# Rewriting the expert stage of a four-stage kernel: transposed first product, and the row normalisation moved from VectorE to ScalarE

## The edit

The first product swaps its operands: 128 columns of the expert's matrix are the stationary side and the 128 tokens the moving side, in 48 matmuls of 128 columns, where there were 12 of 512. Its result is already transposed, so the two transposes of the hidden tile and the copies `hut` out of PSUM go; the second product runs one step earlier and `ps_y`, `sg`, `h`, `hh`, `hl` have two buffers each. VectorE no longer computes `xn`; it computes one number per row, `offset_x` = -mean * rs, and ScalarE computes `xn` = rs * x + offset_x as the last operation of its step. The FP4 chunk of a step is q+3 (VectorE and ScalarE) and q+2 (GpSimd), where it was q+2, q+1 and q+1; GpSimd's subtraction `w_lo` comes first in its step, behind `xl`. The hardware loop, the copies of index columns that it needed, and the last two steps go. VectorE makes all four `c_lo`, where GpSimd made one, and ScalarE reads that context once, not twice.

```diff
@@ stage1 @@
-    sg = work[:, 0:D]
-    hu = work[:, D:2 * D]
-    xout = work[:, 2 * D:4 * D].rearrange("p (b d) -> p b d", b=2)
-    hut = work[:, 4 * D:5 * D]
-    huh = work[:, 5 * D:5 * D + D // 2].bitcast(BF16)
-    hul = work[:, 5 * D + D // 2:6 * D].bitcast(F16)
+    sg = work[:, 0:2 * D].rearrange("p (b d) -> p b d", b=2)
+    h = work[:, 2 * D:4 * D].rearrange("p (b d) -> p b d", b=2)
+    xout = work[:, 4 * D:6 * D].rearrange("p (b d) -> p b d", b=2)
+    hh = work[:, 6 * D:7 * D].bitcast(BF16).rearrange("p (b d) -> p b d", b=2)
+    hl = work[:, 7 * D:8 * D].bitcast(F16).rearrange("p (b d) -> p b d", b=2)
     ps_x = core.bank("ps_x", F16, scope)
     ps_z = [core.bank(f"ps_z{b}", F32, scope) for b in range(2)]
-    ps_h = core.bank("ps_h", BF16, scope)
-    ps_y = core.bank("ps_y", F32, scope)
+    ps_y = [core.bank(f"ps_y{b}", F32, scope) for b in range(2)]
...
+    STEPS = range(-4, SLOTS)
+    slot_of = lambda q, ahead: q + ahead if 0 <= q + ahead < SLOTS else None
+    chunk_of = lambda q: q + 3 if 0 <= q + 3 < CHUNKS else None
...
+        def gather(s):
+            if s >= RING:
+                pool.wait_ge(xn_done, s - RING + 1)
+            at = bass.IndirectOffsetOnAxis(ap=gather_i[:, s:s + 1], axis=0)
+            pool.indirect_dma_start(out=xin[:, s % RING, :], out_offset=None, in_=x, in_offset=at)\
+                .then_inc(gathered[s % RING], 16)
+        pool.wait_ge(sorted_, 1)
+        for s in range(RING):
+            gather(s)
+        def low_words(c):
+            cols = slice(c * CHUNK, (c + 1) * CHUNK)
+            pool.wait_ge(w_hi_done, c + 1)
+            pool.tensor_tensor(core.w_lo[:, cols], word[:, c % RING, :].bitcast(F32), core.w_hi[:, cols], ALU.subtract)\
+                .then_inc(w_lo_done, 1)
+        for q in STEPS:
+            if 0 <= q + 2 < CHUNKS:
+                if (s := slot_of(q, 3)) is not None:
+                    pool.wait_ge(xl_done, s + 1)
+                low_words(q + 2)
+            if (s := slot_of(q, 4)) is not None:
+                pool.wait_ge(var_done, s + 1)
+                if s > 0:
+                    pool.wait_ge(rs_done, s)
                 pool.tensor_tensor(var_eps[:], mean_var[:, 1:2], core.const[:, 0:1], ALU.add).then_inc(eps_done, 1)
...
+                pool.wait_ge(eps_done, s + 1)
                 pool.tensor_tensor(rs_guess[:], var_eps[:], core.neg_half[:, 0:1], ALU.pow).then_inc(guess_done, 1)
...
+            if (s := slot_of(q, 6)) is not None and s >= RING:
+                gather(s)
+            if (s := slot_of(q, 0)) is not None:
+                pool.wait_ge(sorted_, 2)
+                pool.wait_ge(xout_done, s + 1)
...
+        low_words(CHUNKS - 1)
...
             act.wait_ge(ctx_in[e], 16)
-            ctx_e = core.stage[:, e * KT * D:(e + 1) * KT * D]
...
-                act.activation(ctx_e, ctx_e, ACT.Copy, scale=CS).then_inc(c_scaled, 1)
...
-            act.activation(c_hi[:, e].rearrange("p k d -> p (k d)"), ctx_e, ACT.Copy,
-                           scale=1.0 if e < POOL_CTX else CS).then_inc(c_hi_done, 1)
...
+            act.activation(c_hi[:, e].rearrange("p k d -> p (k d)"), core.stage[:, e * KT * D:(e + 1) * KT * D],
+                           ACT.Copy, scale=CS).then_inc(c_hi_done, 1)
+        for q in STEPS:
+            if (s := slot_of(q, 3)) is not None:
+                act.wait_ge(xn_done, s + 1)
+                if s > 0:
+                    act.wait_ge(xt_mm, s)
                 act.activation(xh[:], xn, ACT.Copy).then_inc(xh_done, 1)
...
+            if (s := slot_of(q, 1)) is not None:
+                act.wait_ge(h_done, s + 1)
+                if s > 1:
+                    act.wait_ge(y_mm, s - 1)
+                act.activation(hh[:, s % 2, :], h[:, s % 2, :], ACT.Copy).then_inc(hh_done, 1)
+            if (s := slot_of(q, 0)) is not None:
+                act.wait_ge(y_mm, s + 1)
+                if s > 1:
+                    act.wait_ge(scattered[s % 2], 16 * (s // 2))
+                act.activation(xout[:, s % 2, :], ps_y[s % 2][:], ACT.Copy, scale=gate_scaled[:]).then_inc(xout_done, 1)
+            if (c := chunk_of(q)) is not None:
+                act.wait_ge(w_ready, c + 1)
+                act.activation(core.w_hi[:, c * CHUNK:(c + 1) * CHUNK], word[:, c % RING, :].bitcast(F32), ACT.Copy)\
+                    .then_inc(w_hi_done, 1)
+            if (s := slot_of(q, 2)) is not None:
+                act.wait_ge(z_mm, s + 1)
+                if s > 1:
+                    act.wait_ge(h_done, s - 1)
+                act.activation(sg[:, s % 2, :], ps_z[s % 2][:], ACT.Silu, scale=1 / (XS * CS)).then_inc(sg_done, 1)
+            if (s := slot_of(q, 3)) is not None:
+                act.wait_ge(xt_mm, s + 1)
+                if s > 0:
+                    act.wait_ge(z_mm, s)
                 act.activation(xt[:], ps_x[:], ACT.Copy).then_inc(xt_done, 1)
...
+            if (s := slot_of(q, 4)) is not None:
+                act.wait_ge(offset_done, s + 1)
+                if s > 0:
+                    act.wait_ge(xl_done, s)
+                act.activation(xn, xin[:, s % RING, :], ACT.Identity, scale=rs[:], bias=offset_x[:]).then_inc(xn_done, 1)
...
+        def expert_of(s):
+            return pe.value_load(expert[0:1, s:s + 1], min_val=0, max_val=E - 1)
+        def hidden(bank, e):
+            for f in range(KT):
+                for k in range(KT):
+                    hi, lo = (xt[:, part * D + k * P:part * D + (k + 1) * P] for part in range(2))
+                    c_h, c_l = (m[:, bass.ds(e, 1), k, f * P:(f + 1) * P].rearrange("p a d -> p (a d)") for m in (c_hi, c_lo))
+                    out = bank[:, f * P:(f + 1) * P]
+                    pe.matmul(out, c_h, hi, start=(k == 0), stop=False)
+                    pe.matmul(out, c_h, lo, start=False, stop=False)
+                    mm = pe.matmul(out, c_l, hi, start=False, stop=(k == KT - 1))
+            return mm
...
+        for q in STEPS:
+            if q == -3:
                 pe.wait_ge(var_done, 1)
...
+                keep_busy(pe, ps_y[0][:], core.ident_f16[:], at_row[:, 0:KT, :].rearrange("p c r -> p (c r)"), SPARE_1)
+            if (s := slot_of(q, 2)) is not None:
+                z_expert = expert_of(s)
+                if s == 0:
                     pe.wait_ge(c_lo_done, E)
...
+                pe.wait_ge(xt_done, s + 1)
+                if s > 1:
+                    pe.wait_ge(h_done, s - 1)
+                hidden(ps_z[s % 2], z_expert).then_inc(z_mm, 1)
+            if (s := slot_of(q, 3)) is not None:
+                pe.wait_ge(xl_done, s + 1)
+                if s > 0:
+                    pe.wait_ge(xt_done, s)
...
+            if (s := slot_of(q, 1)) is not None:
+                y_expert = expert_of(s)
+                pe.wait_ge(hl_done, s + 1)
+                if s > 1:
+                    pe.wait_ge(xout_done, s - 1)
+                down(ps_y[s % 2], hh[:, s % 2, :], hl[:, s % 2, :], y_expert).then_inc(y_mm, 1)
...
-        for e in range(POOL_CTX, E - 1):
+        for e in range(2):
             split_context(e)
...
+        for q in STEPS:
+            normalised, chunk = slot_of(q, 4), chunk_of(q)
+            if (s := slot_of(q, 3)) is not None:
+                if s > 0:
+                    dve.wait_ge(xt_mm, s)
+                dve.wait_ge(xh_done, s + 1)
                 dve.tensor_tensor(xl[:], xn, xh[:], ALU.subtract).then_inc(xl_done, 1)
...
+            if normalised is not None:
+                s = normalised
+                dve.wait_ge(gathered[s % RING], 16 * (s // RING) + 16)
+                if s > 0:
+                    dve.wait_ge(var_done, s)
+                dve.bn_stats(stats[:], xin[:, s % RING, :]).then_inc(stats_done, 1)
+                dve.wait_ge(stats_done, s + 1)
+                if s > 0:
+                    dve.wait_ge(rs_done, s)
+                    dve.wait_ge(xn_done, s)
+                dve.bn_aggr(mean_var[:], stats[:]).then_inc(var_done, 1)
+            if (s := slot_of(q, 1)) is not None:
+                dve.wait_ge(sg_done, s + 1)
+                if s > 1:
+                    dve.wait_ge(hl_done, s - 1)
+                dve.scalar_tensor_tensor(h[:, s % 2, :], ps_z[s % 2][:], HS / (XS * CS), sg[:, s % 2, :],
+                                         ALU.mult, ALU.mult).then_inc(h_done, 1)
+            if chunk is not None:
+                b, used = chunk % RING, chunk // RING
                 dve.wait_ge(word_in[b], 32 * used + 32)
                 dve.tensor_scalar(word[:, b, :], word[:, b, :], shift[:], 3, ALU.logical_shift_left,
                                   ALU.arith_shift_right).then_inc(shifted, 1)
...
+                dve.wait_ge(shifted, chunk + 1)
                 dve.tensor_scalar(word[:, b, :], word[:, b, :], 0x8E000000 - (1 << 32), None, ALU.bitwise_and)\
                     .then_inc(masked, 1)
...
+            if (s := slot_of(q, 1)) is not None:
+                dve.wait_ge(hh_done, s + 1)
```

(192 more changed lines are left out.)

## What the kernel has to compute

```python
def _L0_xattn_ref(hidden_states, token_ids, Wg, Wu, Wd):   # all three weights are ctx_2048
    tid = jnp.clip(token_ids, 0, VOCAB - 1)
    expert_ids = jnp.minimum(tid // tokens_per_expert, E - 1)
    out = jnp.zeros_like(hidden_states)
    for e in range(E):                                      # E = 4
        g = jax.nn.silu(jnp.einsum('bsd,fd->bsf', hidden_states, Wg[e]))
        u = jnp.einsum('bsd,fd->bsf', hidden_states, Wu[e])
        y = jnp.einsum('bsf,df->bsd', g * u, Wd[e])
        out = jnp.where((expert_ids == e)[..., None], y, out)
    return out

x = x + jnp.tanh(g_xattn[0]) * _L0_xattn_ref(_layernorm(x, axis=-1), itok, ctx_2048, ctx_2048, ctx_2048)
x = x + jnp.tanh(g_ffn[0]) * _L0_ffn_ref(_layernorm(x, axis=-1), ...)   # FP4 weights, dequantised
x = x + jnp.tanh(g_xattn[1]) * _L1_xattn_ref(...)
x = x + jnp.tanh(g_ffn[1]) * _L1_ffn_ref(...)
```

## The kernel as it stood

| quantity | value |
|---|---|
| time, median of 3 runs | 854.35 us (853.57 to 856.8) |
| span of the profiled execution | 851.3 us |
| PE busy / DVE busy / ACT busy / POOL busy | 724.0 / 631.7 / 389.0 / 420.2 us |
| stretch 90 to 130 us: DVE / PE / POOL / ACT busy | 38.23 / 32.23 / 29.16 / 25.81 of 40.00 us |
| granted TensorE clock in 90 to 130 us and in 180 to 220 us | 1.00 and 0.72 |
| last matmul of stage 1 to first row read back by stage 2 | 187.99 to 200.85 us |

### Its profile

How to read it: one execution, slowest core, us unless ns; L and a number is a source line. 1 busy time by engine, 2 the same in 40 slices (tenths; PEclk the granted TensorE clock), 3 DMA queues, 4 the chain that set the end, 5 groups by cost and what they waited for, 6 DMA issues and landing times. The chain is left out here.

```text
span 851.3 us, 15032 instructions
## 1 busy us (share of the span) xinstructions
PE 724.0 (85%) x3795; PEld 340.2 (40%) x3796; DVE 631.7 (74%) x1089; ACT 389.0 (46%) x576; POOL 420.2 (49%) x591
## 2 busy tenths in 40 slices
PE   0678788763989999899989999979479999999997
PEld 0234344331434444444434444434134444444443
DVE  7699999974474278636864378885579999999984
ACT  5256665651233222331224112110258787878874
POOL 4457777544232252324332343453346867677741
PEclk9999999996899999999999999989799999999999
DMA  5545555846911120111102020000100000000001
GB/s 198 149 115 134 145 156 130 270 123 175 263 33 59 43 64 17 49 49 54 45 25 74 25 75 0 0 0 0 50 0 13 13 25 25 12 25 12 27 13 38
DMA packets 21312, 57.94 MB, mean 68 GB/s; under 512 B 2592, under 2 KB 5408, under 8 KB 20640
## 3 DMA queue, kind: packets, MB, share of 16 engines
q1 hardware_dynamic: 15808, 42.35, 16.8%
q0 software_dynamic: 5472, 15.21, 6.5%
HBM read 48.38 MB, written 9.18 MB: 68 GB/s over the span
## 5 line engine op out<-in xcount | busy, mean ns | idle before, releaser
L799 POOL TENSOR_TENSOR s_hl<-s_h,s_hh (+2 forms) x44 | 54.4, 1236 | 106.5 <-ACT s_hh L871 106.5
L871 ACT ACTIVATE s_hh<-s_h x44 | 27.7, 630 | 142.1 <-DVE s_h L1037 142.1
L1037 DVE SCALAR_TENSOR_TENSOR s_h<-s_ps_u,s_sg (+1 forms) x44 | 30.3, 690 | 81.3 <-PE s_ps_u L938 68.4
L936 PE MATMUL s_ps_g<-s_xt,w_hi 128*128 (+1 forms) x176 | 69.4, 394 | 5.4 <-issue 4.0
L961 PE MATMUL s_ps_y<-w_hi,s_hh 128*128 128x512 bf16 x176 | 67.7, 384 | 5.2 <-POOL s_hl L799 5.2
L937 PE MATMUL s_ps_g<-s_xt,w_hi 128*128 (+1 forms) x176 | 69.5, 395 | 0.0
L938 PE MATMUL s_ps_g<-s_xt,w_lo 128*128 (+1 forms) x176 | 69.1, 393 | 0.0
L962 PE MATMUL s_ps_y<-w_lo,s_hh 128*128 128x512 bf16 x176 | 67.7, 385 | 0.0
L963 PE MATMUL s_ps_y<-w_hi,s_hl 128*128 128x512 bf16 x176 | 67.6, 384 | 0.0
L1509 PE MATMUL s_ps_g<-tern,s_xqt 128*128 128x512 fp8e4 x256 | 66.6, 383 | 0.9 <-ACT s_xqt L1425 0.9
L936 PE MATMUL s_ps_u<-s_xt,w_hi 128*128 (+1 forms) x176 | 66.8, 380 | 0.0
(11 more groups left out here) (283 smaller groups left out, 1825.8 us busy)
## 6 DMA issues: line engine op xcount, KB each, us to landing
stage<-staged SPq DMA_DIRECT2D x32, 512.0 KB, 3.4
tern<-packed SPq DMA_DIRECT2D x22, 384.0 KB
chunk_scale<-scales SPq DMA_DIRECT2D x22, 192.0 KB
stage<-ctx_t SPq DMA_DIRECT2D x4, 1024.0 KB, 9.9
out<-resid SPq DMA_DIRECT2D x16, 256.0 KB, 2.0
resid<-x SPq DMA_DIRECT2D x3, 1024.0 KB, 10.3
resid<-rows_after_experts POOLq DMA_DIRECT2D x3, 1024.0 KB, 13.4
resid<-rows_after_experts POOLq DMA_DIRECT2D x4, 256.0 KB, 5.7
```

Source lines behind the costliest of these rows:

```text
L799: pool.tensor_tensor(hl[:, bass.ds(f, 1), :].rearrange("p a t -> p (a t)"), h[:, bass.ds((b + f) % 2, 1), :].rearrange("p a t -> p (a t)") ...
L936: pe.matmul(bank, core.w_hi[:, cols], x_hi, start=(k == 0), stop=False)
```

## Measured

New time over old: 1.0148, so slower.

The kernel after the change takes 866.15 us (864.58 to 868.77), against 853.96 us of the kernel before in the same comparison: ratio 1.0148, 95% interval 1.0115 to 1.0181. It is slower by about 12 us.

What follows compares the result with a forecast made beforehand. Stage 1 was taken as bound by VectorE, then by a longer loop through VectorE and ScalarE: sixteen steps +14 us, start about +3, end about -4, sum +13 on 854.35; predicted 867 us, range 854 to 882.

Steps and rivals of the forecast that it cites:

- VectorE's part: Stage 1 loop, from xl to the end of the chunk's scaling: 4.76 us plus about 0.4 for the shift held up by w_lo.
- VectorE's work: Stage 1: VectorE's own work falls to about 6.0 us a step and is not expected to become the period.
- The long xl: Stage 1, VectorE: xl takes 2.57 us while GpSimd runs w_lo; 1.9 us a step goes with w_lo behind xl.
- The period: Stage 1, one step of the loop through VectorE and ScalarE: about 8.7 us, 0.9 more than before.
- ScalarE's part: Stage 1 loop, w_hi, silu, xt, new xn and xh before the next xl: 3.7 us, about 3.5 after small overlaps.
- The sixteen full steps: Stage 1, the longer period over 16 full steps: +14 us.
- The start: Start of stage 1: about 3 us more.
- the two ways that were named: Start of stage 1: one more c_lo on VectorE, and two early steps with the same loop; together about 3 us.
- The end of the stage: End of stage 1, one step shorter and without the second transposes: gives back about 4 us.
- TensorE's short matmuls: First product in stage 1: the 48 short matmuls should fit into TensorE's idle time.
- The strongest other side: Stage 1: waits overlap more, period is VectorE's own 6.0 to 6.5 us, kernel about 830 us; faster by over 0.5%: 0.13.

## Review

### Why the prediction was right

**The main cause.** The change lost 12 us because it closed a loop between two engines that run their instructions in program order. ScalarE's cast of an FP4 chunk (w_hi) moved to the step in which VectorE scales that chunk, so it waits for VectorE to be nearly through its step, and silu, the copy xt, the new normalisation pass xn and the cast xh stand behind it. VectorE's next step cannot begin before xh. In the timeline after the change VectorE's part is 4.90 us, ScalarE's 3.74, together a period of 8.64 us against 7.90 before, with VectorE idle for 3.03 us of each step. The proof is the kernel in which that cast got one step of slack (GpSimd's subtraction, which needs its result, moved one chunk with it, and nothing else changed): period 7.21 us, 839.4 us in place of 866.15. The loss needs both moves together, that of w_hi and that of xn: with xn back on VectorE and w_hi left where the change put it, the period was 7.79 us and the time 849.04 us.

**VectorE would lose work, and not gain from it.** The prediction said that VectorE's work would fall to about 6.0 us a step and that this would not become the period. Both held, with somewhat less work than said: between 90 and 130 us VectorE's busy time fell from 38.23 to 25.32 us of 40, which is about 7.5 us a step before and 5.5 after, while the steps grew longer. Of these 2 us, 1.9 come from the long xl that became short; what xn took off VectorE (0.6 us) is largely made up by the offset and a slower shift.

```profile
90.00:130.00 40.00, 32.73 (x300) 20.71 (x304) 25.32 (x57) 22.72 (x34) 27.64 (x25) 1.00 0.52 127
```

(Columns after the length: PE, PEld, DVE, ACT and POOL busy us with counts, granted TensorE clock, DMA share, GB/s.)

**The long xl was GpSimd's doing.** The prediction put 1.9 us of each xl down to w_lo, GpSimd's subtraction running over it. With one wait added to the old kernel, so that w_lo starts behind xl, xl fell from 2.57 to 0.69 us and the kernel from 852.85 to 835.88 us, so this part of the change was worth 17 us by itself, and the loop cost more than that. Where the two overlapped before, w_lo ran from 110.74 to 112.39 us and xl ended at 112.95, 0.56 us after it: xl stood still until w_lo was done. The Trainium skill, page "SBUF — State Buffer", section "SBUF: two separate sides", has the rule: VectorE and GpSimd share one pair of ports under an exclusive lock, which a VectorE operation with two SBUF inputs needs too, and the loser blocks for the other's whole instruction. The trace agrees with the blocking; it also shows that silu times z, with one input from PSUM, ran its usual 0.67 us in the middle of w_lo after the change. On who gets the lock the records do not follow the page's "starts first": xl's record begins at 110.38 us, before that of w_lo at 110.74, and xl still lost; GpSimd was then busy with a scatter's issue until 110.71. A smaller case from the start of the stage is plainer still:

```profile
45.59 2.27 DVE L606 TENSOR_TENSOR rs<-newton,rs_guess 128x1 f32<-128x1 f32 x1
...
46.18 1.65 POOL L366 TENSOR_TENSOR w_lo<-tern,w_hi 128x768 bf16<-128x768 f32 x1
```

This operation on one number per row takes 0.16 us in nearly all other steps, so it could have been over at 45.75, and yet it ended at 47.86, just after w_lo. In both cases w_lo was the next thing in GpSimd's queue behind the issue of an indirect DMA. That issue alone does not block: with w_lo behind xl, an xl ran its 0.69 us from 102.41 under a scatter's issue (101.72 to 102.73). Whether w_lo holds the ports before its record begins is not shown. The time of a collision is lost on whatever operation stands there: in four of the old kernel's steps it was this small one, in twelve xl.

**The terms of the sum.** The period was forecast at 8.7 us and is 8.64. Inside it two errors cancel. VectorE's part was put at 4.76 us plus 0.4 and is 4.90, mostly because the shift lost 0.2 us to w_lo, not 0.4 (0.82 us in place of 0.62). ScalarE's part was put at about 3.5 us and is 3.74, because its xn takes 0.81 us, not the 0.63 of the cast of that size. That the sum came out so close is luck in part. The sixteen full steps were forecast to add 14 us and added 11.9: the old steps took 7.90 us on average, not the 7.81 of the one step that was read (1.4 us), and the new ones 8.64, not 8.7 (1 us). The start was forecast at +3 and was +3.7, but by one only of the two ways that were named: the fourth c_lo on VectorE (2.28 us) does stand in front of the first xl, but the first gathered tile came 2.4 us earlier and paid for it (statistics at 22.90 us, before 25.30), so the first xl starts at 29.89 us against 30.47. All of it came from the other way, the next two steps, in which the same loop already runs: 15.0 us in place of 10.7. The end of the stage was forecast at -4 and gave -3.2, and another -0.9 lies in the stages behind it, which the change does not touch. In all +13 was forecast and 12.2 measured (866.15 less 853.96).

**TensorE's short matmuls fitted into its idle time**, as forecast, but they are dearer than the column count says. The 48 matmuls of 128 columns of the first product start at 104.07 to 108.00 us, 84 ns apart on average; the 12 of 512 columns before started 215 ns apart. The product took about 4.0 us where it took 2.6. None of this reached the end: its results lay ready for 2.8 us before ScalarE took them, and with one step of slack for w_hi the same 48 matmuls stood in a period of 7.21 us. The Trainium skill, page "TensorE: Matmul & The Clock Gate", section "Back-to-back issue gap", gives 81 ns a matmul for streams of weight load and matmul with 128 columns, and the mean of 84 ns is near it. It is no price per matmul here, though: in the kernel with slack for w_hi the first 30 of the 48 start 56 ns apart, and with a third of the matmuls left out the other 32 start 127 ns apart, over the same 3.93 us, both at a granted clock of 1.00. What sets this spacing was not tested. The 131 ns that the page gives for 512 columns is not what was measured here (215 ns).

**The strongest other side did not come**, the 6.0 to 6.5 us period of VectorE alone: VectorE's step needs xh from ScalarE, and ScalarE reached it last. With the slack for w_hi the period still was 7.21 us, since VectorE's offset, ScalarE's xn and xh and VectorE's xl remain a chain.

**What the move of the normalisation was worth.** With xn back on VectorE and the rest of the rewrite kept, the kernel took 849.04 us: the normalisation on ScalarE costs 17 us here (14.5 of them in stage 1), although it takes 0.57 us a step off the busier engine and gives it only 0.16 back for the offset. On VectorE it ran in the shadow of ScalarE's w_hi, silu and xt; on ScalarE it lies in the chain. That the other parts of the rewrite nearly balance (849.04 against 852.85 us, ratio 0.9973 with an interval of 0.9939 to 1.0008) is measured. The balance is one of a gain and a loss: the order of GpSimd alone was worth 17 us on the old kernel (835.88 us), and the rest of the rewrite gives 13 of them back, with VectorE waiting 1.78 us a step for xh. How those 13 us split among the move of w_hi, the dropped transposes and the shorter end was not measured, nor was the kernel with both xn on VectorE and slack for w_hi.

### What to carry to other kernels

When engines run in program order and hand tiles to each other in both directions, add up the loop that goes through both queues, not the busy time of each engine: here VectorE, the busiest engine of the stage, lost about a quarter of its busy time per step and every step got longer. Before moving a pass to the less busy engine, look for what stands ahead of it in that queue and how late in the step it is released; one step of slack on a side product was worth 25 us or more. When an experiment takes work away, look in its trace whether that work got shorter: a third of the matmuls went and the product took as long as before. And look for instructions far longer than others of their shape: xl at 2.57 us beside 0.69 showed a collision with GpSimd that one wait turned into 17 us.

### What the runs showed of the hardware that was not expected

ScalarE's pass with a scale and an offset per row takes 0.81 us for 128x512 (f32 to f32), its cast of the same tile to f16 0.63 us, and VectorE's subtract-and-multiply 0.58 us on average. In the kernel with w_lo behind xl, a VectorE operation with one tile as input, the integer shift of 128x768 (its second operand is one number per row), was blocked by w_lo just as xl had been: 1.69 us in place of 0.62, ending 0.41 us after w_lo. After the change w_lo started 0.17 us behind the statistics and ran over the rest of them, and they kept their 0.69 us.
